# Attention scores and values with the attended sequence innermost, all their products on VectorE, and the four input projections first

## The chip, the cores and the metric

The kernel runs on the 8 cores of one Trainium2 chip. Each core takes its own slice of the work and exchanges nothing with the others. The metric is the device time in microseconds of the slowest core, and the number quoted for a kernel is the median of several runs. The profile shows one execution; its span runs from the first to the last instruction of a core.

## What is computed

The input x is 8 sequences of 1024 steps with 128 features. Two blocks follow one another, each with a residual and a layer norm behind it. Cut to what matters:

```python
# block 1, a linear recurrence: three input projections, a complex scan over the steps, a small MLP, layer norm
u = einsum('btd,edh->ebth', x, W_in) + b_in          # u[0], u[1] drive the scan, u[2] is a skip
h = associative_scan(combine, (lam, gamma * (u[0] + 1j*u[1])), axis=1)
out = h.real @ W_mid[0] - h.imag @ W_mid[1] + u[2] + biases
y = layernorm(gelu(out @ w1 + b1) @ w2 + b2 + out)
x = layernorm(x + y)

# block 2: attention ALONG THE 8 SEQUENCES (S=8 of the input's first axis), then experts
qkv = layernorm(x) @ qkv_weight.T                     # 16 heads of 8, 4 key/value heads, each used by 4 heads
scores = einsum('sbhd,tbhd->bhst', q, k) * scale      # s and t run over the 8 sequences, causal
attn = einsum('bhst,tbhd->sbhd', softmax(scores), v)
h2 = x + attn @ proj.T
l2 = layernorm(h2)
gate = top2(softmax(l2 @ router.T))                   # 8 experts
moe = sum_e gate_e * (gelu(l2 @ w1[e]) @ w2[e])
x = layernorm(x + h2 + moe)
```

## The kernel before, in words

**Tiling.** A core has 128 consecutive steps of all 8 sequences. In the first block the features are on the partitions and the steps run along the free axis; from the first layer norm on, the 128 steps are on the partitions. The 8 sequences fall into two halves, q = 0 (sequences 0 to 3) and q = 1 (4 to 7), and nearly every stage exists once for each half. A half has four PSUM banks, `bank[q][0..3]`.

**Order.** Nothing is scheduled by a planner: each engine runs a list written out by hand at the end of its block (`@block.sync`, `gpsimd`, `vector`, `scalar`, `tensor`), and semaphores tie the lists together. An instruction that waits holds up all that stands behind it in its engine's list.

**Start.** TensorE makes three input projections (`project_in`, two instructions each), then transposes the rotation tables (`transpose_table`) as VectorE finishes them, and sums all earlier steps of the sequences in `prefix(0, j)` and `prefix(1, j)`, j = 0 to 6. The fourth projection, `project_in(1, 1)`, stands behind `prefix(0, 4)`, and waits until VectorE has read the bank that it shares with `project_in(0, 1)` (`rot_done`). VectorE turns the projections in `rotate_in`, enters the prefix sums in `enter`, scans in `scan`. After that come the small MLP and the layer norm of each half.

**Attention.** It doesn't use TensorE for the scores, as only 8 sequences attend to one another at each step. For sequence s, `qk_product` multiplies q of s with the keys of sequences 0 to s into `prod` (128 x 128(s+1) numbers), and `scores_sum` adds up each head's 8 products on VectorE. `scores_shift` takes the maximum over t and subtracts it, ScalarE's `exp_scores` applies the exponential, `softmax` sums over t and divides, `pv_product` multiplies probabilities and values, and `values_sums` adds over t. The products are shared out: `POOL_S = [(0, 1), (4, 5, 6)]` go to GpSimd, `DVE_S = [(2, 3), (7,)]` to VectorE, and VectorE makes all sums. `scores` and the probabilities lie as (s, t, head), `vx` (the values, copied out of PSUM by ScalarE's `evac_qkv` and repeated for each group of heads) as (t, head and d). `values(s)` lies as (head and d, t), so that the sum over t reads neighbours.

**Behind it.** For each half: `transpose_att`, `evac_att`, `project_att`, then on VectorE `residual` (the sum with x1 and the statistics), on GpSimd the rsqrt, on ScalarE `normalise_xh2`, then `transpose_xh2`, `evac_l2`, GpSimd's `split_l2`, `route`, and the experts: `expert_in` (three instructions for each of two parts) and `expert_out` (16 instructions). TensorE's list runs the experts of half 0 first and puts the attention's last steps for half 1 between them: `transpose_att(1)` behind `experts(0, 0, 3)`, `transpose_xh2(1)` behind `experts(0, 4, 5)`. VectorE's `top_logit` and `gate` turn the router's logits into the weights of the experts, which ScalarE's `weigh` needs.

## Time and profile before

| | |
|---|---|
| median of 3 runs | 155.13 us (154.69 to 155.8) |
| profiled execution | 155.12 us |
| its span, slowest core (core 3) | 153.3 us |
| spans of the eight cores | 150.1 to 153.3 us |
| mean granted TensorE clock of the cores | 0.854 to 0.905 |
| busy on the slowest core | PE 120.1, DVE 101.8, ACT 61.6, POOL 58.0 us |

The profiled execution took 1.8 us more than its slowest core's span; that part lies around the instructions. Busy times are sums over stages that are bound by different engines, so they say little without the order in time. All views below are of the slowest core unless another is named.

### The profile page before, as it was taken

What the parts mean: (1) busy time and instruction counts of PE and PEld (TensorE: products, weight loads), DVE (VectorE), ACT (ScalarE), POOL (GpSimd) and SP (SyncE); (2) the same over time, 40 slices, a digit from 0 to 9 for tenths busy, and PEclk for the clock granted to TensorE, in tenths of its full rate; (3) what the DMA queues carried; (4) which work ended last, traced back from release to release, by engine and by line L of the source; (5) the groups of instructions that cost most, each with busy time, mean ns of one, the idle gap of its engine ahead of it and who ended that gap; (6) DMA issues with size and microseconds to landing.
All of it is one profiled execution on the core that took longest, in us unless ns stands there. A gap on an engine that the chain in (4) does not pass through costs nothing.

```text
span 153.3 us, 1835 instructions; the slowest of 8 cores (150.1 to 153.3 us)
## 1 busy us (share of the span) xinstructions
PE 120.1 (78%) x558; PEld 85.6 (56%) x558; DVE 101.8 (66%) x337; ACT 61.6 (40%) x135; POOL 58.0 (38%) x59
## 2 busy tenths in 40 slices
PE   0564999999999974737270499999999999999920
PEld 0312444444444634626150377999889889999920
DVE  2899990789989996768999779923223396003482
ACT  3015011910003148386511855556863157763300
POOL 6000006093000028280994099633755905440011
PEclk9996599999999999555555556999999999999995
DMA  4899999200000000000000000000000000200002
GB/s 69 211 309 312 336 345 325 124 0 0 0 0 4 0 0 2 0 0 0 2 0 0 0 0 4 0 0 0 2 4 0 0 2 4 68 0 0 0 0 68
DMA packets 4041, 8.41 MB, mean 55 GB/s; under 512 B 448, under 2 KB 1472, under 8 KB 3776
## 3 DMA queue, kind: packets, MB, share of 16 engines
q1 hardware_dynamic: 4032, 8.31, 17.6%
q8 instruction: 4, 0.07, 0.2%
q14 instruction: 5, 0.04, 0.1%
HBM read 7.78 MB, written 0.52 MB: 54 GB/s over the span
## 4 chain that ended last, share of the span: by engine, by line
PE 58%; DVE 17%; issue 9%; ACT 9%; POOL 2%; DMA 1%; POOLq 1%; DVEq 0%; ACTq 0%
PE sums L938 17%; PE rest L1040 12%; PE sums L1025 5%; PE rest L954 4%; PE sums L1026 4%; PE sums L1027 4%; DVE scores L574 3%; ACT xprev L804 2%; PE rest L991 2%; DVE prod L222 2%; PE rest L961 1%; DMA vecs<-vecs_dram 1%; DVE etmp L395 1%; DVE prod L232 1%; PE rest L978 1%
## 5 line engine op out<-in xcount | busy, mean ns | idle before, releaser
L1040 PEld LDWEIGHTS rest<-ew,xprev 128*128 128x128 f32 x240 | 29.0, 192 | 1.2
L1040 PE MATMUL rest<-ew,xprev 128*128 128x128 f32 x240 | 29.0, 275 | 0.0
L938 PE MATMUL sums<-xprev,tableT 128*128 128x512 f32 x56 | 27.3, 636 | 0.0
L288 POOL TENSOR_TENSOR rs<-var_eps,minus_half 128x4 f32<-128x4 f32 x10 | 10.1, 1011 | 43.3 <-DVE var_eps L539 43.3
L847 ACT ACTIVATE xprev<-sums 128x512 f32<-128x512 f32 x32 | 18.2, 608 | 12.2 <-PE sums L1027 11.8
L660 DVE SCALAR_TENSOR_TENSOR z<-rest,gates,z 128x128 f32<-128x128 f32 x28 | 8.0, 344 | 20.9 <-PE rest L1040 20.9
L938 PEld LDWEIGHTS sums<-xprev,tableT 128*128 128x128 f32 x56 | 11.2, 208 | 11.9 <-issue 11.9
L1025 PE MATMUL sums<-l_high,ew_low 128*128 128x512 f32 x32 | 14.9, 465 | 0.2 <-POOL l_low L320 0.2
L315 POOL TENSOR_TENSOR z<-z,post 128x512 f32<-128x512 f32 x8 | 10.1, 1269 | 10.5 <-ACT post L839 10.5
L1026 PE MATMUL sums<-l_low,ew_high 128*128 128x512 f32 x32 | 13.5, 422 | 0.0
L1027 PE MATMUL sums<-l_high,ew_high 128*128 128x512 f32 x32 | 13.4, 420 | 0.0
L839 ACT ACTIVATE post<-rest,gates 128x128 f32<-128x128 f32 x32 | 9.1, 369 | 8.1 <-PE rest L1040 6.7
L277 POOL TENSOR_TENSOR drive<-prod 128x512 f32<-128x512 f32 x2 | 2.6, 1292 | 25.0 <-DVE prod L467 25.0
L920 PE MATMUL rest<-xT,win 128*128 128x512 f32 x8 | 5.9, 876 | 5.4 <-DMA xT<-xT_dram 5.4
L232 POOL TENSOR_TENSOR prod<-post,vx 128x128 f32<-128x128 f32 (+4 forms) x5 | 8.4, 1728 | 4.0 <-DVE post L601 4.0
L768 ACT ACTIVATE table<-rest,derived 128x512 f32<-128x512 f32 x2 | 1.4, 687 | 21.1 <-PE rest L954 21.1
L467 DVE SCALAR_TENSOR_TENSOR prod<-rest,vecs,gphase 128x512 f32<-128x512 f32 x8 | 5.5, 744 | 5.1 <-PE rest L920 5.1
L507 DVE CUSTOM_DVE_ANT_0 post<-sums,win,drive 128x256 f32<-128x256 f32 x16 | 7.6, 542 | 1.2 <-DVE drive L496 0.7
L222 POOL TENSOR_TENSOR prod<-qk 128x128 f32<-128x128 f32 (+4 forms) x5 | 7.9, 1608 | 0.0
L1025 PEld LDWEIGHTS sums<-l_high,ew_low 128*128 128x128 f32 x32 | 6.5, 204 | 2.0 <-ACT xprev L847 0.9
L1027 PEld LDWEIGHTS sums<-l_high,ew_high 128*128 128x128 f32 x32 | 6.6, 205 | 1.6
L991 PE MATMUL rest<-attw,state 128*128 128x192 f32 x16 | 5.9, 546 | 2.0 <-ACT state L777 2.0
(163 smaller groups left out, 213.7 us busy)
## 6 DMA issues: line engine op xcount, KB each, us to landing
xprev<-xprev_dram SPq DMA_DIRECT2D x14, 256.0 KB, 9.2
ew<-ew_dram SPq DMA_DIRECT2D x2, 1024.0 KB, 14.8
xT<-xT_dram SPq DMA_DIRECT2D x2, 256.0 KB, 4.9
x_in<-x_dram SPq DMA_DIRECT2D x1, 512.0 KB, 10.4
out<-z SPq DMA_DIRECT2D x4, 128.0 KB, 1.8
mixw<-mixw_dram SPq DMA_DIRECT2D x1, 384.0 KB, 9.6
win<-win_dram SPq DMA_DIRECT2D x1, 192.0 KB, 8.6
attw<-attw_dram SPq DMA_DIRECT2D x1, 164.0 KB, 10.4
```

The lines of the kernel that those rows point to most:

```text
L222: return g.tensor_tensor(o, q, kk, ALU.mult)
L232: return g.tensor_tensor(o, pr, v, ALU.mult)
L288: g.tensor_tensor(rs[:, n, half(q)], var[:, half(q)], minus_half[:], ALU.pow).then_inc(rstd_sem, 1)
L315: g.tensor_tensor(res[:, half(q), :], res[:, half(q), :], by_seq(weighed[:, q, e % 2, :]), ALU.add).then_inc(added, 1)
L839: last = a.activation(weighed[:, q, e % 2, cols(n)], bank[q][2 + e % 2][:, cols(n)], ACT.Copy, scale=gates[:, n, e:e + 1])
L847: a.activation(hT[:, q, e % 2, f, :], bank[q][f], ACT.Gelu_apprx_tanh).then_inc(hT_done, 1)
L938: last = t.matmul(bank[q][part], tableT[:, j, part, :], xprev[:, q, j, :], start=(j == 0), stop=(j == NCH - 1))
L991: last = t.matmul(bank[q][2 + m][:, 256 * k:256 * k + QKV], lnT[:, q, cols(s)], qkv_w, start=True, stop=True)
L1025: t.matmul(bank[q][f], wl, l2_high[:, q, :], start=True, stop=False)
L1026: t.matmul(bank[q][f], wh, l2_low[:, q, :], start=False, stop=False)
L1027: t.matmul(bank[q][f], wh, l2_high[:, q, :], start=False, stop=True).then_inc(h_ps, 1)
L1040: last = t.matmul(moe_bank(q, e, n)[:, cols(n)], hT[:, q, e % 2, f, cols(n)], ew2[:, e, f, :], start=(f == 0), stop=(f == NF - 1))
```

## The change

The scores and probabilities are kept as (s, head, t) and the values as (head and d, t), so that t is innermost everywhere. All products of the attention go to VectorE, and GpSimd makes none. `project_in(1, 1)` moves in front of the table transposes; for that, the second half's projections use two banks of their own, and `mix_skip` and `mlp_in` wait for the rotation that frees theirs. ScalarE's, VectorE's and TensorE's lists are reordered in a few places.

```diff
-        vx = sb("vx", P, NS, NH * HD)
+        vx = sb("vx", P, NH * HD, NS)
-        scores = sb("scores", P, NS, NS, NH)
+        scores = sb("scores", P, NS, NH, NS)
-        u_bank = [(bank[1][2], bank[1][3]), (bank[0][3], bank[1][3])]
+        u_bank = [(bank[1][2], bank[1][3]), (bank[0][2], bank[0][3])]
-        POOL_S = [(0, 1), (4, 5, 6)]
-        DVE_S = [(2, 3), (7,)]
...
         def pv_product(g, s):
             n = s + 1
-            o = values(s).rearrange("p (h d) t -> p t h d", d=HD)
-            pr = probs[s][:, 0:n, :].unsqueeze(3).to_broadcast([P, n, NH, HD])
-            v = vx[:, 0:n, :].rearrange("p t (h d) -> p t h d", d=HD)
+            o = values(s).rearrange("p (h d) t -> p h d t", d=HD)
+            pr = probs[s][:, :, 0:n].unsqueeze(2).to_broadcast([P, NH, HD, n])
+            v = vx[:, :, 0:n].rearrange("p (h d) t -> p h d t", d=HD)
...
@@ gpsimd's list
-            qk_products(0)
-            pv_products(0)
-            qk_products(1)
             rstd_xh2(0)
             split_l2(0)
-            pv_products(1)
             sum_base(0)
...
@@ vector
             def scores_sum(s):
-                return v.tensor_reduce(scores[:, s, 0:s + 1, :].rearrange("p t h -> p (t h)"),
-                                       prod[:, ROW[s]:ROW[s + 1], :].rearrange("p t (h d) -> p (t h) d", d=HD), AX.X, ALU.add)
+                return v.tensor_reduce(scores[:, s, :, 0:s + 1].rearrange("p h t -> p t h"),
+                                       prod[:, ROW[s]:ROW[s + 1], :].rearrange("p t (h d) -> p t h d", d=HD), AX.X, ALU.add)
...
             def scores_shift(q):
                 dve.wait_ge(scores_done, q + 1)
-                ss = scores[:, half(q), 0:HALF * q + HALF, :]
-                link(v.tensor_reduce(smax[:, half(q), :], ss.rearrange("p s t h -> p s h t"), AX.X, ALU.max))
                 n = HALF * q + HALF
-                v.tensor_tensor(all_probs[:, q, :, 0:n, :], ss,
-                                smax[:, half(q), :].unsqueeze(2).to_broadcast([P, HALF, n, NH]), ALU.subtract).then_inc(shift_done, 1)
+                ss = scores[:, half(q), :, 0:n]
+                link(v.tensor_reduce(smax[:, half(q), :], ss, AX.X, ALU.max))
+                v.tensor_tensor(all_probs[:, q, :, :, 0:n], ss,
+                                smax[:, half(q), :].unsqueeze(3).to_broadcast([P, HALF, NH, n]), ALU.subtract).then_inc(shift_done, 1)
...
@@ vector's list
             scores_products(1)
-            scores_sums(1, 0)
-            scores_pool_sum(1, 0)
-            scores_pool_sum(1, 1)
             residual(0)
-            scores_pool_sum(1, 2)
+            scores_sums(1)
             scores_shift(1)
+            top_logit(0)
             softmax(1)
-            top_logit(0)
+            gate(0)
             values_products(1)
-            gate(0)
             values_sums(1)
...
@@ scalar
-                    a.activation(vx[:, t, :].rearrange("p s (r c) -> p s r c", r=REP),
+                    a.activation(vx[:, :, t].rearrange("p (r c) s -> p s r c", r=REP),
...
@@ scalar's list
             normalise_xh(1)
-            normalise_x1(0)
             evac_ln(1)
             exp_scores(0)
+            normalise_x1(0)
             evac_qkv(1)
...
             normalise_xh2(0)
+            evac_l2(0)
             exp_scores(1)
-            evac_l2(0)
...
             normalise_xh2(1)
+            gelu_expert(0, 6)
             evac_l2(1)
-            gelu_expert(0, 6)
...
@@ tensor
-                if part and q:
-                    pe.wait_ge(rot_done, q)
...
             def mix_skip(q):
-                pe.wait_ge(rot_done, 1)
+                pe.wait_ge(rot_done, 2 - q)
...
             def mlp_in(q):
                 pe.wait_ge(outT_done, 2 * q + 1)
-                pe.wait_ge(rot_done, 2)
+                pe.wait_ge(rot_done, 2 - q)
...
@@ tensor's list
             project_in(1, 0)
+            project_in(1, 1)
...
-                if j == 4:
-                    project_in(1, 1)
...
-            experts(0, 4, 5)
+            experts(0, 4, 6)
             transpose_xh2(1)
-            experts(0, 5, 6)
+            expert_in(0, 7)
             route(1)
-            experts(0, 6, NE)
+            expert_out(0, 6)
+            experts(0, 7, NE)
             experts(1, 0, NE)
```

The functions that shared out the products and their semaphores (`qk_pool`, `pv_pool`) go; `scores_products`, `scores_sums`, `values_products` and `values_sums` run over all four sequences of a half.

## Rows read from the trace of the kernel before

**Rows 1.** The page: busy tenths and granted clock in 40 slices of 3.83 us

```profile
POOL 6000006093000028280994099633755905440011
PEclk9996599999999999555555556999999999999995
```

**Rows 2.** The chain that ended last: start us, us, engine, tile, line

```profile
27.08 0.86 PE rest L920 x2
...
80.23 0.61 DVE drive L620
...
89.64 0.79 PE sums L1025
```

**Rows 3.** Spans and mean granted clock of two of the eight cores

```profile
core 1: 150.2 us, clock 0.884
...
core 3: 153.3 us, clock 0.854
```

**Rows 4.** TensorE of core 3 in order: start, us, line, [idle before <-releaser]

```profile
5.44 4.83 PE L920 MATMUL rest<-xT,win 128*128 128x512 f32 x6 [5.44 <-DMA xT<-xT_dram]
13.33 0.44 PE L929 MATMUL sums<-ident,table 128*128 128x128 f32 x1 [3.06 <-issue]
...
20.89 0.27 PE L929 MATMUL sums<-ident,table 128*128 128x128 f32 x1
```

**Rows 5.** The same stretch on core 1

```profile
6.72 5.46 PE L920 MATMUL rest<-xT,win 128*128 128x512 f32 x6 [6.72 <-DMA xT<-xT_dram]
13.32 0.30 PE L929 MATMUL sums<-ident,table 128*128 128x128 f32 x1 [1.14 <-issue]
...
18.19 0.27 PE L929 MATMUL sums<-ident,table 128*128 128x128 f32 x1
```

**Rows 6.** The same stretch on core 5

```profile
19.31 0.27 PE L929 MATMUL sums<-ident,table 128*128 128x128 f32 x1
```

**Rows 7.** The same stretch on core 7

```profile
13.23 0.30 PE L929 MATMUL sums<-ident,table 128*128 128x128 f32 x1 [1.77 <-issue]
```

**Rows 8.** VectorE and ScalarE of core 3, first half of the attention

```profile
66.57 1.16 DVE L222 TENSOR_TENSOR prod<-qk 128x384 f32<-128x384 f32 x2 [2.18 <-ACT vx L785]
69.47 0.58 DVE L590 TENSOR_REDUCE smax<-scores 128x64 f32<-128x256 f32 x1
72.65 1.80 DVE L232 TENSOR_TENSOR prod<-post,vx 128x384 f32<-128x384 f32 x2
74.48 1.66 DVE L614 TENSOR_REDUCE xprev<-prod 128x128 f32<-128x384 f32 x4
...
66.16 0.38 ACT L785 ACTIVATE vx<-rest 128x256 f32<-128x256 f32 x1
```

**Rows 9.** VectorE of core 3, second half of the attention and the gate

```profile
76.06 1.33 DVE L222 TENSOR_TENSOR prod<-qk 128x1024 f32<-128x1024 f32 x1
77.42 1.22 DVE L574 TENSOR_REDUCE scores<-prod 128x128 f32<-128x1024 f32 x1
...
83.44 1.01 DVE L590 TENSOR_REDUCE smax<-scores 128x64 f32<-128x512 f32 x1
...
89.70 0.19 DVE L633 TENSOR_TENSOR rt<-rest,rt 128x32 f32<-128x32 f32 x1
89.81 2.94 DVE L232 TENSOR_TENSOR prod<-post,vx 128x1024 f32<-128x1024 f32 x1
92.58 0.16 DVE L646 TENSOR_REDUCE rt<-rt 128x4 f32<-128x32 f32 x1
...
93.01 1.04 DVE L648 TENSOR_TENSOR ranked<-rt 128x32 f32<-128x32 f32 x1
...
96.92 3.79 DVE L614 TENSOR_REDUCE xprev<-prod 128x128 f32<-128x1024 f32 x4
```

**Rows 10.** TensorE of core 3 at the two visits of half 1 among the experts

```profile
103.03 0.60 PE L978 MATMUL sums<-ident,xprev 128*128 128x128 f32 x4
...
111.44 0.66 PE L978 MATMUL rest<-ident,xprev 128*128 128x128 f32 x4 [0.55 <-ACT xprev L804]
```

More of the change, by code:

```diff
@@ L293, in shift @@
                 g.tensor_tensor(shifts[:, n, half(q)], minus_mean[:, m, half(q)], rs[:, n_rs, half(q)], ALU.mult).then_inc(shift_sem, 1)
-            def qk_products(q):
-                pool.wait_ge(qkv_done, 4 * q + 4)
-                for s in POOL_S[q]:
-                    qk_product(g, s).then_inc(qk_pool, 1)
-            def pv_products(q):
-                pool.wait_ge(probs_done, q + 1)
-                for s in POOL_S[q]:
-                    pv_product(g, s).then_inc(pv_pool, 1)
             def sum_base(q):
@@ L568, in scores_products @@
                 dve.wait_ge(qkv_done, 4 * q + 4)
-                for s in DVE_S[q]:
+                for s in tiles(q):
                     last = qk_product(v, s)
@@ L573, in scores_sum, with scores_sums @@
             def scores_sum(s):
-                return v.tensor_reduce(scores[:, s, 0:s + 1, :].rearrange("p t h -> p (t h)"),
-                                       prod[:, ROW[s]:ROW[s + 1], :].rearrange("p t (h d) -> p (t h) d", d=HD), AX.X, ALU.add)
-            def scores_sums(q, n):
+                return v.tensor_reduce(scores[:, s, :, 0:s + 1].rearrange("p h t -> p t h"),
+                                       prod[:, ROW[s]:ROW[s + 1], :].rearrange("p t (h d) -> p t h d", d=HD), AX.X, ALU.add)
+            def scores_sums(q):
                 dve.wait_ge(qk_dve, q + 1)
-                scores_sum(DVE_S[q][n])
-            def scores_pool_sum(q, k):
-                dve.wait_ge(qk_pool, sum(map(len, POOL_S[:q])) + k + 1)
-                last = scores_sum(POOL_S[q][k])
-                if k == len(POOL_S[q]) - 1:
-                    last.then_inc(scores_done, 1)
+                for s in tiles(q):
+                    last = scores_sum(s)
+                last.then_inc(scores_done, 1)
             def scores_shift(q):
                 dve.wait_ge(scores_done, q + 1)
-                ss = scores[:, half(q), 0:HALF * q + HALF, :]
-                link(v.tensor_reduce(smax[:, half(q), :], ss.rearrange("p s t h -> p s h t"), AX.X, ALU.max))
                 n = HALF * q + HALF
-                v.tensor_tensor(all_probs[:, q, :, 0:n, :], ss,
-                                smax[:, half(q), :].unsqueeze(2).to_broadcast([P, HALF, n, NH]), ALU.subtract).then_inc(shift_done, 1)
+                ss = scores[:, half(q), :, 0:n]
+                link(v.tensor_reduce(smax[:, half(q), :], ss, AX.X, ALU.max))
+                v.tensor_tensor(all_probs[:, q, :, :, 0:n], ss,
+                                smax[:, half(q), :].unsqueeze(3).to_broadcast([P, HALF, NH, n]), ALU.subtract).then_inc(shift_done, 1)
             def softmax(q):
@@ L597, in softmax @@
                 dve.wait_ge(exp_done, q + 1)
-                link(v.tensor_reduce(ssum[:, half(q), :], all_probs[:, q, :, 0:n, :].rearrange("p s t h -> p s h t"), AX.X, ALU.add))
+                pp = all_probs[:, q, :, :, 0:n]
+                link(v.tensor_reduce(ssum[:, half(q), :], pp, AX.X, ALU.add))
                 link(v.reciprocal(srec[:, half(q), :], ssum[:, half(q), :]))
-                pp = all_probs[:, q, :, 0:n, :]
-                v.tensor_tensor(pp, pp, srec[:, half(q), :].unsqueeze(2).to_broadcast([P, HALF, n, NH]), ALU.mult).then_inc(probs_done, 1)
+                v.tensor_tensor(pp, pp, srec[:, half(q), :].unsqueeze(3).to_broadcast([P, HALF, NH, n]), ALU.mult).then_inc(probs_done, 1)
             def values_products(q):
                 dve.wait_ge(probs_done, q + 1)
-                for s in DVE_S[q]:
+                for s in tiles(q):
                     last = pv_product(v, s)
@@ L610, in values_sums @@
                 dve.wait_ge(pv_dve, q + 1)
-                for s in (*DVE_S[q], *POOL_S[q]):
-                    if s in POOL_S[q]:
-                        dve.wait_ge(pv_pool, sum(map(len, POOL_S[:q])) + POOL_S[q].index(s) + 1)
+                for s in tiles(q):
                     last = v.tensor_reduce(att[:, q, cols(s)], values(s), AX.X, ALU.add)
```

13 lines of the change are left out of this document (5 added, 8 removed).

## The prediction

> **What bounds the kernel now.** I read the spans of the cores first, then the chain that ended last, then each engine in order of time. The chain has three parts. To 43 us it is TensorE: from the first table on, the prefix sums run without a gap, and the fourth projection (L920, 0.86 us) lies among them on the chain [rows 2]. From there to 89.64 the chain changes hands between the engines; between 66.57 and 80.2 it is nearly all VectorE's attention for half 0 and its first products for half 1, up to `residual(0)` at 80.23, after which come rsqrt, normalising, transposes and the split. From 89.64, where the first expert product starts [rows 2], TensorE works to the end, and the only wait of note is 0.55 us ahead of `transpose_xh2(1)` [rows 10]. So time is gained in the first two parts if the experts start earlier, in the third if that gap closes; all else about VectorE after 80 us costs nothing as long as TensorE finds its operands.
>
> The second thing to see is the clock. The slowest core is core 3, 3.1 us behind core 1 [rows 3], with the same program. Core 3's granted clock is at the lower level of 1.2 GHz in the fourth and fifth slice [rows 1], and it reaches the transposes ahead of its third group of prefix products at 20.89 us, core 1 at 18.19 [rows 4, 5]: 2.70 of the 3.1 us are lost there. On core 3 TensorE's three projections end at 10.27 and it stands idle for 3.06 us before the tables; on core 1 the data come later, the projections end at 12.18 and the idle time is 1.14 us [rows 4, 5]. Both transposes ahead take 0.44 and 0.30 us, which is the lower and the full clock. Of the eight cores only 1 and 4 keep the full clock through this stretch; the smallest idle time after which it was lost is core 7's, 1.77 us [rows 7]. Core 5, idle nearly as long as core 3 but recovering sooner, is there at 19.31 [rows 6], 1.12 us behind core 1.
>
> **The fourth projection moved (-0.86 us, and the clock).** Two instructions leave the prefix sums: 0.86 us less on the chain [rows 2]. In front they run in core 3's idle 3.06 us [rows 4], before the tables are there, and cost nothing; were that cover gone they would cost up to 1.7 us at the lower clock. They no longer wait for `rot_done`, since their banks are free. `rotate_in(1)` can follow `rotate_in(0)` at once. `mix_skip(0)` and `mlp_in(0)` now wait for the second rotation, which is over some 15 us before they are reached. TensorE's prefix sums have no wait in them, and they have none on core 1 either, which passes them earlier, so the loads are ahead and the whole 0.86 us arrives at VectorE's `enter(1)` and behind.
>
> What is left of the idle time is 3.06 - 0.86 = 2.2 us on core 3, and on core 7 0.9 us, below core 1's 1.14 that kept the clock. By these rows core 7 and its like keep the clock, core 3 is still above 1.77 and may lose it, but it has then worked longer at the full clock before it stands still. I take the middle between its own loss and core 5's, (2.70 + 1.12) / 2 = 1.9, so a gain of 0.8 us for the slowest core; bounds 0 and 2.7. The Trainium skill (TensorE: Matmul & The Clock Gate, What's actually happening) says that the default state is throttled and activity releases it; that the busier core kept its clock agrees with it. Taken strictly it would make the recent work decide and not the gap, and the whole 2.7 us would come back.
>
> **Attention of half 0 (+0.4 us).** The values' copy now writes every eighth word. The trace has no such write on ScalarE; the nearest are no effect (0.38 us for 256 numbers [rows 8]) and VectorE's old value product, which wrote every eighth word at 2.94 / 1024 = 2.9 ns a number against 1.3 for the key product of the same size [rows 9], so +1.6 ns x 256 = 0.4 us. Only the last copy lies on the path. Taken: 0.2, range 0 to 0.4.
> The query-key products are 1280 numbers instead of 896 (two more instructions, for sequences 0 and 1, until now on GpSimd beside them). 896 took 1.16 us [rows 8], so 1280 take 1.7: +0.55.
> The sums read as before. The maximum over t and the sum over t now read neighbours. 256 numbers took 0.58 and 512 took 1.01 us with strides [rows 8, 9]; the sum of neighbours passed 1024 in 1.22 [rows 9], so 256 take 0.42: twice -0.16, and in half 1 twice -0.33. Two operations get an operand repeated along the innermost axis; 32 such numbers took 0.19 us [rows 9], which is no visible cost; the bound above is 0.35 us for both.
> The value products: 1280 instead of 896 numbers, but neighbours. At 1.3 ns they take 1.7 us, against 1.80 [rows 8]: -0.1. If they kept the old 2.0 ns they would take 2.6: +0.8. The Trainium skill (Vector Engine (DVE) Microarchitecture Reference, Measured stream behaviour on trn2) says a port runs at full rate only for runs of two or more adjacent words that start on an 8-byte boundary; steps of 24 words on the output cost 2.50 ns, pairs on an odd word 1.30. The rows' 2.9 and 1.3 ns agree with the first part, and by the second the sequences with an odd number of t would be somewhat dearer, some 0.1 us here and 0.4 in half 1.
> Sum: 0.2 + 0.55 - 0.32 - 0.1 = +0.35; range -0.1 to +1.7. `values_sums(0)`, 1.66 us from 74.48 [rows 8], then ends at about 76.5.
> `scores_products(1)` is now all of 3328 numbers. VectorE's sums of 3328 took 3.79, and at the product's 1.3 ns it is 4.3 [rows 9]; taken 3.9. It ends at 80.4 to 80.8, where `project_att(0)`, 0.35 us later too, delivers. So `residual(0)` starts at 80.6, +0.4, and with it the experts. The moves on ScalarE's list (`exp_scores(0)`, `evac_l2(0)` ahead) take nothing off the path: before, each stood ready in time.
>
> **Attention of half 1 (hidden, with 1 us to spare).** After the statistics of half 0 at 82.8, the sums (3.8) and the shift (1.4) end at 88.0. Then `top_logit(0)` stands in front: VectorE waits for the router until 89.9 (its second instruction was at 89.70 [rows 9], +0.4 with all else), and softmax, queued behind, ends at 92.3 (three operations of 512, 2.0 in sum by the rates above). `gate(0)` took from 92.58 to 96.92, 4.3 us [rows 9]; in it L648 took 1.04 us for 32 numbers where L633 took 0.19, while GpSimd was busy all the time [rows 1, 9]. Without GpSimd's products I take 2.1: gate over at 94.4. Value products 3328 x 1.3 = 4.3 to 98.7, sums 3.8 [rows 9] to 102.5. TensorE reaches `transpose_att(1)` at 103.03 + 0.4 = 103.4 [rows 10]. Hidden, by 0.9 us; it costs whatever it exceeds that, as every expert step stands behind it.
>
> **The experts' order (-0.55 us).** The transposes of half 1 stand 3.2 us later on TensorE's list (one `expert_in`, one `expert_out`), so its gap of 0.55 us [rows 10] closes: the operand was ready at 111.4, TensorE comes at about 114.1. The other moves there keep one step of work between each product and its reader; I cost them at nothing, with up to 0.3 us if ScalarE's `gelu_expert(0, 7)`, now behind `evac_l2(1)`, is late.
>
> **Sum for core 3.** 153.3 - 0.86 + 0.4 - 0.55 = 152.3 without the clock; with 0.8 from the clock 151.5. With the 1.8 us around the span: 153.3. The profiled execution, 155.12, is at the median, so nothing is added.
>
> **The rivals.**
> (a) The clock gives nothing: one of the cores whose data come early still falls to the lower clock as core 3 did. For it: 2.2 us idle against 1.77 lost. Against: more work just before. 155.12 - 1.0 = 154.1; with the dearer copy and operands, 155.0.
> (b) All cores keep the clock: 154.1 - 2.7 = 151.4. For it: the recent work counts, and it has doubled. The rule of the Trainium skill (TensorE: Matmul & The Clock Gate, What's actually happening) ends here.
> (c) Slower: the value products of half 1 stay at the old 2.9 ns on VectorE, because the cost was in the repeated operand or in the engine and not in the output's steps. Then 3328 x 2.9 = 9.6 us to 104.0, sums to 107.8, and TensorE stands 4.4 us before `transpose_att(1)`. With +0.8 in half 0: 154.1 + 0.8 + 4.4 = 159.3. It decides from (4.3 + 0.9) / 3328 = 1.6 ns a number. Against it: key products, same operands' size and all in neighbours, take 1.3 ns.
>
> **How the numbers follow.** Forecast, clock partly regained, 0.50 (own range 152.5 to 154.0); (a) 0.27; (b) 0.14; (c) 0.09. The range leaves out (c)'s upper part and the edge of (b): 151.6 to 155.4. About 1% is what a measurement of this kernel can tell from no change, here 153.6 and 156.7. Faster: (b) and somewhat over two thirds of the forecast's case, 0.50. Slower: 0.08 from (c). Same: 0.42.
>
> **What would show it.** Fourth projection in front: no L920 piece among the prefix sums. Clock: the slices after 11.5 us at full clock, and the cores' spans closer together. Half 0: key products about 1.7 us, value products 1.7, `residual(0)` 0.5 us earlier by the span's clock. Half 1: `gate(0)` about 2 us long, `transpose_att(1)` without a wait. No gap before `transpose_xh2(1)`. The forecast is wrong if value products cost over 1.6 ns a number, if the copy of the values costs over 0.4 us more, or if another engine's list now holds TensorE up in the experts.

## The result, and the profile after it

The changed kernel takes 153.54 us, the median of 19 runs (151.95 to 154.3), against 155.13 us for 19 runs of the kernel before: a ratio of 0.9879, with a 95% interval of 0.9853 to 0.9905. The forecast was 153.3, and the border that it drew between faster and no change 153.6. A second measurement of both (e10) gave 153.01 us and 0.9862 [0.9824, 0.9900]. The profiled execution is the fastest of the 19, 151.95 us, so it is read by its stages and not for its total. Here and below the ratios come from undisturbed runs alone, and can differ a little from the quotient of two medians.

All eight cores of the changed kernel, which are to be read against [rows 3]:

```profile
core 0: 149.4 us, clock 0.876
core 1: 148.3 us, clock 0.898
...
core 3: 149.4 us, clock 0.876
core 4: 149.7 us, clock 0.897
...
core 7: 150.2 us, clock 0.879
```

In the profiles the cores lay 3.2 us apart before and lie 1.9 apart now. That is this one execution: over all those behind the ratios the eight spans lie 2.6 to 2.9 us apart in the kernel before (mean of each set) and 3.5 in the changed one (2.9 in e10). What follows is core 7, now the slowest. From its page, the busy share of GpSimd and the granted clock in 40 slices of 3.75 us, against [rows 1]:

```profile
POOL 6000008910000235500003240433908907530020
PEclk9999999899999998555555559989999999999996
```

TensorE is at the full clock from the first slices to 60 us, where the attention leaves it without work. The lower level in the fourth and fifth slice is gone, on this core. On GpSimd the products are gone between 66 and 97 us, and what is left there is rsqrt, the split and the weighing.

The chain that ended last (start, us of one, engine and line), against [rows 2]:

```profile
40.51 0.86 PE rest L916 x2
...
63.47 1.71 DVE prod L220 x4
...
77.23 0.70 DVE drive L598
...
86.75 0.79 PE sums L995
```

The prefix sums end at 40.51 instead of 43.39. `residual(0)` starts at 77.23 instead of 80.23, and the first expert product at 86.75 instead of 89.64. Nearly all of the 3 us was there before the attention: VectorE's first product begins 3.10 us earlier (63.47 against 66.57), and the stretch from there to `residual(0)` is even somewhat longer than core 3's was: 13.76 us against 13.57, as VectorE's own order has `residual(0)` at 80.14 on core 3.

VectorE on core 7 (start, us in all, line, output and inputs, count; in brackets the idle time ahead and what ended it), against [rows 8, 9]:

```profile
63.47 1.70 DVE L220 TENSOR_TENSOR prod<-qk 128x128 f32<-128x128 f32 x4 [1.97 <-ACT vx L757]
...
66.91 0.42 DVE L571 TENSOR_REDUCE smax<-scores 128x64 f32<-128x256 f32 x1
...
69.77 1.80 DVE L230 TENSOR_TENSOR prod<-post,vx 128x128 f32<-128x128 f32 x4
...
73.18 3.82 DVE L220 TENSOR_TENSOR prod<-qk 128x640 f32<-128x640 f32 x4
77.23 0.69 DVE L598 TENSOR_TENSOR drive<-sums,x_in 128x512 f32<-128x512 f32 x1 [0.23 <-PE sums L971]
...
83.26 0.69 DVE L571 TENSOR_REDUCE smax<-scores 128x64 f32<-128x512 f32 x1
...
86.58 0.19 DVE L610 TENSOR_REDUCE rt<-rest 128x4 f32<-128x32 f32 x1 [1.91 <-PE rest L982]
...
89.24 0.19 DVE L626 TENSOR_TENSOR ranked<-rt 128x32 f32<-128x32 f32 x1
...
90.89 3.83 DVE L230 TENSOR_TENSOR prod<-post,vx 128x640 f32<-128x640 f32 x4
94.75 3.80 DVE L592 TENSOR_REDUCE xprev<-prod 128x128 f32<-128x640 f32 x4
```

This is the attention's whole price. The first group of a kind counts four instructions of 128, 256, 384 and 512 numbers, 1280 in all; the second 3328. The key products of 1280 take 1.70 us, the value products 1.80; the value products of 3328 take 3.83, or 1.15 ns a number, where [rows 9] had 2.9. The maxima fell from 0.58 to 0.42 and from 1.01 to 0.69. L626, the old L648 with its 32 numbers, takes 0.19 us instead of 1.04, and the gate runs from 88.8 to 91.0 us.

On ScalarE the copy that turns the values, against the 0.38 us of [rows 8]:

```profile
62.82 0.62 ACT L757 ACTIVATE vx<-rest 128x256 f32<-128x256 f32 x1
```

And TensorE on core 7, against [rows 10]: no bracket, so no wait, ahead of `transpose_att(1)` or `transpose_xh2(1)`.

```profile
99.54 0.70 PE L948 MATMUL sums<-ident,xprev 128*128 128x128 f32 x4
...
110.87 0.60 PE L948 MATMUL rest<-ident,xprev 128*128 128x128 f32 x4
```

**Three stages over eight cores.** One core can't tell where the time of a slowest-of-eight went, so I took from each core of both profiles three stretches: to the end of the prefix sums; from VectorE's first attention product to `residual(0)`; from TensorE's `transpose_att(1)` to its end. Before: 42.05 us in the mean (40.7 to 43.4); 14.03 (13.57 to 14.72); 43.7 on every core. After: 40.29 (39.84 to 41.81); 13.76 (13.75 to 13.77); 42.96 on cores 0 to 3, 43.4 on cores 4 to 7. So the prefix sums gave 1.8 us, the attention 0.3 and the experts 0.3 to 0.75, in the mean of the cores.

Between the first two lies a stretch that depends on TensorE's clock. Its projection of q, k and v for half 0 (`project_qkv(0)`) takes 1.57 us on the three cores where the granted clock is 1.00 there (1, 2 and 4) and 2.93 where it is 0.50. From the prefix sums' end to `residual(0)` the former take 35.5 us and the latter 36.7 to 36.9. In the kernel before it made little difference: 36.1 us on the one core with 1.57, 36.2 to 36.8 on the others. What ate it there is shown under e1.

### The profile page after: what moved, and what is told of

Read it like the earlier page. It is cut to its first block, busy times and chain, and to the rows that moved or that the text cites. A ratio compares the mean times of both kernels' runs of the same rounds, so it can differ in the third digit from the quotient of the medians.

```text
span 150.2 us, 1835 instructions; the slowest of 8 cores (148.3 to 150.2 us)
## 1 busy us (share of the span) xinstructions
PE 117.1 (78%) x558; PEld 84.1 (56%) x558; DVE 103.6 (69%) x347; ACT 62.2 (41%) x135; POOL 42.0 (28%) x49
## 3 DMA queue, kind: packets, MB, share of 16 engines
q1 hardware_dynamic: 4032, 8.31, 18.1%
## 4 chain that ended last, share of the span: by engine, by line
PE 61%; DVE 15%; issue 9%; ACT 7%; POOL 3%; DMA 1%; POOLq 1%; DVEq 0%; ACTq 0%
PE sums L908 16%; PE rest L1010 14%; PE sums L995 5%; PE rest L924 5%; PE sums L997 4%; PE sums L996 4%; PE sums L971 2%; PE rest L961 2%; PE sums L948 2%; PE rest L931 1%; DMA vecs<-vecs_dram 1%; DVE etmp L379 1%; DVE prod L230 1%; PE rest L916 1%; DVE prod L220 1%
## 5 line engine op out<-in xcount | busy, mean ns | idle before, releaser
L908 PE MATMUL sums<-xprev,tableT 128*128 128x512 f32 x56 | 25.7, 606 | 0.0
L819 ACT ACTIVATE xprev<-sums 128x512 f32<-128x512 f32 x32 | 18.3, 609 | 9.7 <-PE sums L997 9.1
L908 PEld LDWEIGHTS sums<-xprev,tableT 128*128 128x128 f32 x56 | 10.4, 194 | 11.0 <-issue 11.0
L995 PE MATMUL sums<-l_high,ew_low 128*128 128x512 f32 x32 | 14.7, 459 | 0.2 <-POOL l_low L308 0.2
L303 POOL TENSOR_TENSOR z<-z,post 128x512 f32<-128x512 f32 x8 | 10.4, 1303 | 14.7 <-ACT post L811 14.5
L890 PEld LDWEIGHTS rest<-xT,win 128*128 128x128 f32 x8 | 2.2, 292 | 9.7 <-issue 9.7
L220 DVE TENSOR_TENSOR prod<-qk 128x128 f32<-128x128 f32 (+7 forms) x8 | 5.5, 753 | 2.0 <-ACT vx L757 2.0
L996 PEld LDWEIGHTS sums<-l_low,ew_high 128*128 128x128 f32 x32 | 6.5, 203 | 0.7
## 6 DMA issues: line engine op xcount, KB each, us to landing
ew<-ew_dram SPq DMA_DIRECT2D x2, 1024.0 KB, 13.8
```

The costliest lines, as they stand in the source:

```text
L303: g.tensor_tensor(res[:, half(q), :], res[:, half(q), :], by_seq(weighed[:, q, e % 2, :]), ALU.add).then_inc(added, 1)
L819: a.activation(hT[:, q, e % 2, f, :], bank[q][f], ACT.Gelu_apprx_tanh).then_inc(hT_done, 1)
L890: t.matmul(u_bank[q][part], win[:, part, :], xT[:, q, :], start=True, stop=True).then_inc(u_ps, 1)
L908: last = t.matmul(bank[q][part], tableT[:, j, part, :], xprev[:, q, j, :], start=(j == 0), stop=(j == NCH - 1))
L995: t.matmul(bank[q][f], wl, l2_high[:, q, :], start=True, stop=False)
L996: t.matmul(bank[q][f], wh, l2_low[:, q, :], start=False, stop=False)
```

## The experiments

All were timed beside the kernel before, on three chips: the first four on one (before: 154.82 us), e5 to e8 on the second (154.62), e9 to e12 on the third (154.78). Within each set the ratios share the runs of the kernel before.

### e1: the fourth projection in front, and nothing else

```diff
-        u_bank = [(bank[1][2], bank[1][3]), (bank[0][3], bank[1][3])]
+        u_bank = [(bank[1][2], bank[1][3]), (bank[0][2], bank[0][3])]
...
             project_in(1, 0)
+            project_in(1, 1)
...
-                if j == 4:
-                    project_in(1, 1)
```

> The kernel before with one part of the change: the fourth input projection in front, the second half's projections in two banks of their own, and the waits that go with it. Theory (0.86 us off the prefix sums, and about as much again for the slowest core because fewer cores fall to the lower clock ahead of the tables): 1.3 to 2.0 us faster than before, about 153.5, and most cores at full clock from 13 to 20 us. Rival (the clock plays no part, only the two instructions leave the chain): 0.9 us faster, about 154.3, with as many cores at the lower clock as before (six of eight).

Measured: 153.55 us, 0.9905 [0.9868, 0.9943]. The prefix sums end at 40.40 us in the mean of the cores, 1.65 earlier. Five of the eight cores keep the full clock (they reach the transposes of the third group at 18.1 to 18.4 us), where two did. But its spans still lie between 148.7 and 152.0 us: the slowest, core 2, lost the clock in front (20.09). And the stretch of VectorE takes 13.56 to 14.74 us. The three cores with 14.7 are those whose `project_qkv(0)` took 1.57 us, and they lose in the attention most of what this won. Their VectorE waits for GpSimd. The profile of the kernel before has the same wait, here its core 6:

```profile
64.43 1.16 DVE L222 TENSOR_TENSOR prod<-qk 128x384 f32<-128x384 f32 x2 [0.36 <-ACT vx L785]
...
67.32 0.28 DVE L574 TENSOR_REDUCE scores<-prod 128x16 f32<-128x128 f32 x1 [0.55 <-POOL prod L222]
68.00 0.42 DVE L574 TENSOR_REDUCE scores<-prod 128x32 f32<-128x256 f32 x1 [0.40 <-POOL prod L222]
```

```profile
66.68 0.20 POOL L293 TENSOR_TENSOR shifts<-minus_mean,rs 128x4 f32<-128x4 f32 x1
66.83 1.14 POOL L222 TENSOR_TENSOR prod<-qk 128x128 f32<-128x128 f32 x2
```

Core 7 of e1 stands the same 0.55 us there. GpSimd's two products stand behind its rsqrt work for half 1. On core 6 VectorE begins its products at 64.43 and GpSimd only at 66.83 (the second fence), and VectorE stands 0.55 and 0.40 us. On core 3 VectorE begins at 66.57 and GpSimd at 67.14, in time. Six of the eight cores of before wait so; core 3 and core 5 don't. The difference is TensorE's `project_qkv(0)`, first on core 3 (granted clock 0.50), then on core 6 (1.00):

```profile
62.86 2.92 PE L991 MATMUL rest<-attw,state 128*128 128x192 f32 x8 [0.87 <-ACT state L777]
```

```profile
62.08 1.57 PE L991 MATMUL rest<-attw,state 128*128 128x192 f32 x8 [0.87 <-ACT state L777]
```

The later VectorE gets its operands, the less it waits for GpSimd: with 2.85 to 2.93 us for this projection the stretch takes 13.6 us, with 2.05 to 2.52 us 14.0 to 14.6, with 1.57 us 14.7, on every core of before and of e1.

### e2: does TensorE's work ahead of the gap set the clock?

The kernel before with two extra products behind its three projections, which nobody reads.

```diff
             project_in(1, 0)
+            t.matmul(bank[0][2], win[:, 1, :], xT[:, 1, :], start=True, stop=True)
             pe.wait_ge(ident_ready, 1)
```

> The kernel before with the fourth projection where it was, and one extra product of the same size (win x xT into bank[0][2], read by nobody) behind the third projection, in TensorE's idle time ahead of the tables. No instruction leaves the chain, so any gain is the clock's. Theory (clock): 0.5 to 1.2 us faster than before, about 154.3. Rival (no part for the clock): no change, 155.1. A third (the product delays the table transposes on the cores whose data come late): slower by up to 0.3 us.

Measured: 153.82 us, 0.9918 [0.9884, 0.9952]. Nothing was taken off the chain, and the prefix sums end at 40.93 us in the mean, 1.1 earlier. Seven cores reach their third group at 18.3 to 18.65 us; only core 4 is late, at 20.13. Core 2:

```profile
9.90 1.02 PE L1057 MATMUL rest<-xT,win 128*128 128x512 f32 x2
...
13.56 0.30 PE L929 MATMUL sums<-ident,table 128*128 128x128 f32 x1 [2.64 <-issue]
```

It stood idle 2.64 us and kept the full clock behind it: the transpose took 0.30 us, and the third group begins at 18.65. This is no matter of one execution: in the nine behind the ratio the mean of the eight spans is 150.7 us, against 151.7 before. So the work added in front gives the clock, and it gives by itself most of what moving the projection gave. The Trainium skill (TensorE: Matmul & The Clock Gate, What's actually happening) has it that activity releases the clock from a throttled default; the run agrees, with 1.1 us for work that serves nothing else.

It isn't certain to work, though. Two cores of the changed kernel, core 2

```profile
5.46 5.50 PE L890 MATMUL rest<-xT,win 128*128 128x512 f32 x8 [5.46 <-DMA xT<-xT_dram]
...
13.55 0.30 PE L899 MATMUL sums<-ident,table 128*128 128x128 f32 x1 [2.59 <-issue]
```

and core 4:

```profile
5.75 6.42 PE L890 MATMUL rest<-xT,win 128*128 128x512 f32 x8 [5.75 <-DMA xT<-xT_dram]
...
13.60 0.30 PE L899 MATMUL sums<-ident,table 128*128 128x128 f32 x1 [1.42 <-issue]
14.89 3.49 PE L908 MATMUL sums<-xprev,tableT 128*128 128x512 f32 x4
```

The same eight projections; core 2 idle for 2.59 us keeps the clock, core 4 idle for 1.42 loses it in the first prefix group (3.49 us for four products that take about half that at the full clock) and reaches its third group at 20.38. The length of the gap doesn't decide.

### e3: the attention's layout and VectorE alone, old order elsewhere

```diff
-        POOL_S = [(0, 1), (4, 5, 6)]
-        DVE_S = [(2, 3), (7,)]
-        vx = sb("vx", P, NS, NH * HD)
+        vx = sb("vx", P, NH * HD, NS)
```

(with the rest of the change's attention code and its place in the lists of VectorE, ScalarE and GpSimd)

> The kernel before with the attention's part alone: new layout, all products on VectorE, and the reordering of ScalarE's and VectorE's lists in that stage; projections and the experts' order as before. Theory (it costs the two more products of half 0 and the dearer copy of the values, less the faster maxima): residual of half 0 0.3 us later, total 0.2 to 0.4 us slower, about 155.4; the attention of half 1 stays hidden. Rival (the layout and the free GpSimd are what gained): 0.5 to 1.0 us faster, about 154.4.

Measured: 154.1 us, 0.995 [0.9922, 0.9979]. The edit is faster by some 0.8 us, where the prediction had it 0.35 slower. Between the first product and `residual(0)` lie 13.44 to 13.79 us on all cores, against 13.57 to 14.72. Core 1:

```profile
64.61 1.70 DVE L220 TENSOR_TENSOR prod<-qk 128x128 f32<-128x128 f32 x4 [1.60 <-ACT vx L757]
```

Every core now has about the length that only cores 3 and 5 had, which didn't wait for GpSimd. Over the eight cores that is 0.35 us in the mean and up to 0.9 for the one that waited longest. The mean of the eight spans agrees, over all executions behind the ratio: 151.3 us against 151.7. The rest of the 0.8 (with 0.4 to either side) is in the slowest core alone, and its cause isn't shown. The attention of half 0 is the prediction's failed step.

### e4: the experts' order alone

```diff
-            experts(0, 4, 5)
+            experts(0, 4, 6)
             transpose_xh2(1)
-            experts(0, 5, 6)
+            expert_in(0, 7)
             route(1)
-            experts(0, 6, NE)
+            expert_out(0, 6)
+            experts(0, 7, NE)
```

> The kernel before with the experts' order alone: the transposes of half 1's attention output one expert_in and one expert_out later, router of half 1 behind expert_in(0, 7), ScalarE's gelu of expert 6 ahead of evac_l2(1). Theory: TensorE's 0.55 us gap closes, 0.5 us faster, about 154.6. Rival (another wait takes its place): no change, 155.1.

Measured: 153.72 us, 0.9918 [0.9882, 0.9955]. From `transpose_att(1)` to the end all eight cores take 42.96 us against 43.7: 0.75, in place of the 0.55 of the gap. The transposes of core 4 have no wait in front:

```profile
112.28 0.60 PE L978 MATMUL rest<-ident,xprev 128*128 128x128 f32 x4
```

Of the other 0.2 us the transposes themselves give 0.06 (0.60 against the 0.66 of [rows 10]); where the rest lies stays open.

**The parts and the whole.** By their ratios the parts save 0.95%, 0.5% and 0.8%, together 2.2%; the change saves 1.2 to 1.4%. The half-widths are some 0.4% each, so part of the difference can be chance. The spans that stand on record for every execution show where the rest is. By the mean of the eight cores the parts save 1.80, 0.44 and 0.96 us, together 3.2, and the whole 2.7 (e10: 149.07 against 151.80), with some 0.3 us of uncertainty: nearly the sum. But the time of a kernel is its slowest core's, and that core lies 1.2 to 1.4 us behind the mean in the kernel before and 1.7 to 1.8 in the changed one. e1 alone has 1.8, too, e3 1.1 and e4 1.2. So the cores gain nearly what the parts promise, and the slowest of them gains less. Its granted clock is 0.87 in the mean of the executions, that of all cores 0.885, but so it was before; in which stage it falls back further now stays open.

### e5: the changed kernel with the products shared as before

```diff
+        POOL_S = [(0, 1), (4, 5, 6)]
+        DVE_S = [(2, 3), (7,)]
...
-                for s in tiles(q):
+                for s in DVE_S[q]:
                     last = qk_product(v, s)
```

(and the same for the value products; GpSimd's four calls back in its list, the sums waiting for them)

> The changed kernel with the products shared out as before (GpSimd sequences 0, 1 and 4, 5, 6; VectorE 2, 3 and 7), all else as changed: new layout, orders, projections first. Theory (on a core whose TensorE has the full clock in the projection of q, k and v, VectorE is early and then waits for GpSimd's products up to 1.15 us; on the others sharing saves VectorE 0.55 us for the key products and 0.6 for the value products): from VectorE's first product to residual of half 0 12.6 us on slow-clock cores and up to 13.8 on the others against 13.76 changed; total 0 to 0.6 us faster than the changed kernel, about 153.2 on the scale where before is 155.1. Rival (GpSimd also slows VectorE's own instructions, and its late value products for half 1 reach transpose_att(1)): 0.5 us slower than the changed kernel or more.

Measured: 152.79 us, 0.9893 [0.9852, 0.9934], no different from the changed kernel. VectorE reaches `residual(0)` after 12.1 to 12.9 us on six cores, 0.9 to 1.6 us less than the changed kernel's 13.76; on the other two, with the full clock in `project_qkv(0)`, it takes 13.87. From the experts' start to `transpose_att(1)`, though, all eight take 14.1 to 14.2 us, against 12.7 to 13.8. VectorE loses the time in half 1, here core 0:

```profile
87.42 1.53 DVE L647 TENSOR_TENSOR ranked<-rt 128x32 f32<-128x32 f32 x1
...
89.40 1.41 DVE L651 COPY winners<-top 128x8 f32<-128x8 f32 x1
...
91.54 1.39 DVE L655 TENSOR_TENSOR gates<-ranked,losers 128x32 f32<-128x32 f32 x1
92.85 2.35 DVE L233 TENSOR_TENSOR prod<-post,vx 128x1024 f32<-128x1024 f32 x1
```

```profile
99.09 0.33 PE L969 MATMUL sums<-ident,xprev 128*128 128x128 f32 x1 [0.93 <-DVE xprev L613]
```

Two operations of 32 numbers and a copy of 8 take 1.4 to 1.5 us, and sequence 7's 1024 value products in the new layout 2.35, against 1.22 in the changed kernel. The gate's reduction, reciprocal and MAX8 operations stay at 0.15 to 0.18 us. The Trainium skill (SBUF — State Buffer, Who interferes with whom) says that VectorE and GpSimd share a pair of ports which one instruction holds to its end, while the other stands still; a 32-number operation that takes 1.53 us beside GpSimd's products and 0.19 without them agrees. So the change's move to VectorE is worth nothing that this measurement can tell: it pays for the products itself, and gets back the gate and an undisturbed pass over half 1.

### e6: the changed kernel in the old layout

All products on VectorE, t outermost as before.

```diff
-            o = values(s).rearrange("p (h d) t -> p h d t", d=HD)
-            pr = probs[s][:, :, 0:n].unsqueeze(2).to_broadcast([P, NH, HD, n])
-            v = vx[:, :, 0:n].rearrange("p (h d) t -> p h d t", d=HD)
+            o = values(s).rearrange("p (h d) t -> p t h d", d=HD)
+            pr = probs[s][:, 0:n, :].unsqueeze(3).to_broadcast([P, n, NH, HD])
+            v = vx[:, 0:n, :].rearrange("p t (h d) -> p t h d", d=HD)
```

> The changed kernel with the old layout: scores and probabilities as (s, t, head), values as (t, head and d), all products on VectorE alone. Theory (the old value product's 2.9 ns a number is the output's stride): value products of half 0 2.5 us instead of 1.80, of half 1 8 to 9.6 us instead of 3.83, TensorE waits 3 to 5 us before transpose_att(1), total 157.5 to 159 on the scale where before is 155.1. Rival (the 2.9 ns was GpSimd running beside it): value products about as long as in the changed kernel, total 0.3 us slower than it.

Measured: 155.48 us, 1.0072 [1.0045, 1.0099], about 2% behind the changed kernel. Core 2, the slowest:

```profile
91.17 7.39 DVE L230 TENSOR_TENSOR prod<-post,vx 128x640 f32<-128x640 f32 x4
```

```profile
102.45 0.33 PE L948 MATMUL sums<-ident,xprev 128*128 128x128 f32 x1 [3.08 <-DVE xprev L592]
```

3328 value products take 7.39 us, 2.2 ns a number, where the new layout needs 3.83. TensorE then stands before `transpose_att(1)`, 0.8 to 3.1 us by core. That is rival (c)'s mechanism made real, past the 1.6 ns a number from which (c) decides: layout and move need each other.

Not all of the 2.2 ns is the layout's. In the old layout the output of sequence s is written in steps of s + 1 words, 8 for sequence 7, the product of [rows 9]. That product takes 2.06 and 2.08 us on cores 0 and 4 and 3.12 to 3.15 on the other six. What differs is GpSimd's addition of the weighed experts beside it. Core 0, VectorE and GpSimd:

```profile
94.29 2.06 DVE L230 TENSOR_TENSOR prod<-post,vx 128x1024 f32<-128x1024 f32 x1
```

```profile
94.25 3.12 POOL L303 TENSOR_TENSOR z<-z,post 128x512 f32<-128x512 f32 x1 [7.53 <-ACT post L811]
```

and core 3:

```profile
94.10 3.15 DVE L230 TENSOR_TENSOR prod<-post,vx 128x1024 f32<-128x1024 f32 x1
```

```profile
93.98 1.27 POOL L303 TENSOR_TENSOR z<-z,post 128x512 f32<-128x512 f32 x1 [7.51 <-ACT post L811]
```

On either core one of the two takes its bare time and the other is held up. So I read the 2.9 ns of [rows 9], where GpSimd was multiplying, as 2.0 ns of VectorE's own (2.06 us for 1024 numbers) and 0.9 of standing still for GpSimd; the new layout needs 1.2 (1.22 us). The Trainium skill (Vector Engine (DVE) Microarchitecture Reference, Measured stream behaviour on trn2) has 2.50 ns for a step of 24 words on the output; this step of 8 words took 2.0 here.

### e7 to e9: what the first four suggest

e7 is the changed kernel with GpSimd making the products of sequences 0 and 1 of half 0 only, and starting before its rsqrt for half 1, so that it isn't late. Half 1 stays on VectorE.

```diff
+        POOL_S = [(0, 1), ()]
+        DVE_S = [(2, 3), (4, 5, 6, 7)]
...
-                rstd_x1(q)
+                if q == 0:
+                    rstd_x1(q)
+            qk_products(0)
+            rstd_x1(1)
+            pv_products(0)
```

> The changed kernel with GpSimd taking sequences 0 and 1 of half 0 alone (keys and values), its products ahead of the rsqrt of half 1's x1 in its list; half 1 all on VectorE. Theory (the products come in time when nothing stands before them): VectorE's first product to residual of half 0 12.7 us instead of 13.76, total 0.9 us faster than the changed kernel, about 152.6 on the scale where before is 155.1. Rival (residual then waits for project_att, or the later x1 of half 1 is waited for): 0.4 us faster or less.

Measured: 152.51 us, 0.9822 [0.9770, 0.9875]. The stretch is 13.13 us on five of the eight cores (12.8 to 13.3 on the others), 0.63 less than the changed kernel's, and not the 12.7 hoped for:

```profile
62.79 1.42 DVE L223 TENSOR_TENSOR prod<-qk 128x384 f32<-128x384 f32 x2 [1.95 <-ACT vx L778]
```

VectorE's 896 key products take 1.42 us beside GpSimd's instead of the 1.16 of [rows 8]: started together, they get in each other's way.

e8 is the changed kernel with six extra products, read by nobody, between `project_att(0)` and `transpose_xh2(0)`, where TensorE waits for the layer norm and the clock is at the lower level.

```diff
             project_att(0)
+            for _ in range(3):
+                t.matmul(bank[0][3], win[:, 0, :], xT[:, 0, :], start=True, stop=True)
             transpose_xh2(0)
```

> The changed kernel with three extra products (win x xT into bank[0][3], read by nobody) on TensorE between project_att(0) and transpose_xh2(0), where it stood idle for 5.5 us. Nothing leaves the chain. Theory (the experts then start at the full clock instead of 2.4 to 5.7 us later): first expert product to transpose_att(1) about 12 us instead of 12.7 to 13.8, total 1.0 to 1.8 us faster than the changed kernel. Rival (ScalarE's table load and gelu bound the first experts at either clock): no change or under 0.4 us. A third (the extra products overrun the idle time): slower.

Measured: 152.66 us, 0.9834 [0.9784, 0.9885]. From `residual(0)` to the experts' start it takes 9.05 us instead of 9.5, and from there to `transpose_att(1)` 12.5 to 12.6 us on five cores and 13.3 to 13.7 on three, instead of 12.7 to 12.8 on four and 13.6 to 13.8 on four. The clock was won and lost again, here on core 0 (stretch, then for PE, PEld, DVE, ACT and POOL the busy us and the count, then the granted clock):

```profile
84.00:86.00 2.00, 0.98 (x7) 0.84 (x7) 1.30 (x5) 1.57 (x4) 1.67 (x2) 0.99 0.00 0
86.00:88.00 2.00, 2.00 (x6) 1.59 (x5) 1.86 (x6) 1.45 (x3) 0.83 (x1) 0.50 0.00 0
```

> The changed kernel with both edits that gained: GpSimd takes sequences 0 and 1 of half 0, and three extra products that nobody reads fill TensorE's idle time before transpose_xh2(0). Theory (the two act in different stages and add up): 0.3 us to 0.9 us faster than either, 1.3 to 2.5 us faster than the changed kernel, 151.3 on the scale where before is 155.1. Rival (both gain by letting the slowest core off, and the second finds nothing left): as either alone, 152.6.

e9 has both edits: 151.48 us, 0.9726 [0.9684, 0.9768], a ratio that rests on three executions. Neither e7 nor e8 is clear of the changed kernel's interval (0.9853 to 0.9905) by itself; together they are, and the second edit takes nothing from the first.

### e10 to e12: the yardstick, and more of the same

> The changed kernel unaltered, on the same chip as the others of this group, as their yardstick: ratio to before 0.985 to 0.991.

e10 is the changed kernel again, beside e9, e11 and e12: 153.01 us, 0.9862 [0.9824, 0.9900].

e11 is e9 with two more products, around `route(0)`, so that TensorE doesn't fall idle just ahead of the experts.

```diff
             transpose_xh2(0)
+            t.matmul(bank[1][0][:, 0:256], win[:, 0, :], xT[:, 0, 0:256], start=True, stop=True)
             route(0)
+            t.matmul(bank[1][0], win[:, 0, :], xT[:, 0, :], start=True, stop=True)
```

> As e9, with two more products that nobody reads: 256 columns between transpose_xh2(0) and route(0), 512 columns between route(0) and the first expert product, where TensorE stood idle about 0.9 and 1.0 us. Theory (the clock granted by the first three is lost again just as the experts start, as in the trace of e8; with less idle time it is kept, so first expert product to transpose_att(1) is near 12 us instead of 12.6): 0.3 to 0.6 us faster than e9. Rival (gelu and the products' own length bound that stretch, and the extra products now delay the first expert): 0 to 0.4 us slower than e9.

Measured: 149.81 us, 0.9707 [0.9666, 0.9747], the lowest of all. Core 2 keeps the clock into the experts:

```profile
84.00:86.00 2.00, 1.94 (x7) 0.94 (x7) 1.90 (x5) 1.60 (x3) 2.00 (x2) 1.00 0.00 0
86.00:88.00 2.00, 1.91 (x9) 1.25 (x8) 1.83 (x12) 1.55 (x4) 0.10 (x1) 1.00 0.00 0
```

From the experts' start to `transpose_att(1)` it takes 11.4 us on four cores and 12.4 to 12.6 on the others, where 12 was expected of all. On two of those others, cores 4 and 5, the added products also delay the experts' start, which comes 10.2 us behind `residual(0)` instead of 9.05; that is the rival's mechanism, on part of the cores. Against e9 nothing is gained that shows: the ratios are 0.2% apart. That e11 beats the changed kernel, by 0.9707 / 0.9862 or 1.6%, is clear of both intervals.

e12 is e9 with one more product behind the input projections, as in e2.

```diff
             project_in(1, 1)
+            t.matmul(bank[1][1], win[:, 1, :], xT[:, 1, :], start=True, stop=True)
```

> As e9, with one more product that nobody reads ahead of the table transposes, behind the four projections. Theory (cores whose data come early no longer stand idle over 2 us there, so none falls to the lower clock): 0.3 to 0.8 us faster than e9. Rival (on the cores whose data come late it ends after the first table is there, and delays the prefix sums by up to 0.9 us): no gain or slower than e9.

Measured: 150.67 us, 0.9728 [0.9692, 0.9765]. All eight cores keep the clock in front, and the spans are 147.3 to 147.8 us, nearly equal; but its ratio is e9's. A steadier clock in front brought nothing measurable more. On two cores (1 and 3) the added product ended after the first table was there, and they start it 0.7 us late.

## Why the prediction was right, and where it was wrong

**The total** came out at 153.54 against 153.3, inside the forecast's own range, with the fourth projection and the clock as the largest gain, as forecast. Part of the hit is luck. Measured singly, the three parts save 1.5, 0.8 and 1.3 us (with some 0.6 to either side each), together 3.5, where the prediction had 1.66, -0.4 and 0.55, together 1.8. Two of them so came out better than forecast, one of these with the other sign, and this was made up for, as far as it isn't chance, by something that the prediction had the other way round: it expected the cores' spans closer together, and over all executions they lie further apart (e4, the parts and the whole). The range of 151.6 to 155.4 left out (b)'s own 151.4 and all of (c)'s 159.3, not only their edges.

**The fourth projection: right.** No piece of L920's kind lies among the prefix sums, and they end 1.8 us earlier in the mean of the cores (1.65 in e1), against 0.86 + 0.8 predicted. What was wrong is the reason by which I sized the clock: I compared idle times and took a line near core 7's 1.77 us. Cores idle for 2.59 and 2.64 us kept it and one idle for 1.42 lost it; the work ahead of the gap moved it (e2), though that work had only grown by a third, from six instructions to eight, and not doubled as rival (b) had it. The middle between two rivals was a good number from a poor argument. Neither (a) nor (b) came: five of the eight cores keep the clock in front in e1's profile, seven in the changed kernel's.

**Attention of half 0: the failed step, +0.35 predicted, -0.8 us measured for the edit alone (e3), -0.4 in the mean of the cores.** Each price in it was near: copy +0.24 (predicted 0.2), key products 1.70 (1.7), maxima -0.16 (-0.16), value products 1.80 (1.7). Against core 3 of before they sum to +0.43: the copy, and 0.19 for the stretch, 13.76 against 13.57. But I read the wait for GpSimd from core 3 alone, the slowest core, where there is none, because its TensorE made the projection of q, k and v at the lower clock and VectorE began late. On six of the others VectorE stood up to 0.95 us for GpSimd's two products. So the edit costs the cores with the lower clock there some 0.4 us (the copy and the stretch) and saves those with the full clock, from the prefix sums to `residual(0)`, 0.6 (36.1 before, 35.5 after). Why the slowest core gains more than the mean does stays open. Sequence 0 with its single t cost 0.39 us for its values against 0.29 for its keys; the others with an odd number of t showed no price of their own: 3328 value products took 3.83 us, the same as the key products' 3.82.

**Attention of half 1: right, with one term too dear.** The value products took 3.83 us instead of 4.3 (for the same 3328 numbers of the key products the prediction had taken 3.9, and they took 3.82); the gate 2.2 us (from 88.82 to 90.98), against 2.1; the attention is ready at 98.55, before TensorE comes at 99.54. The margin was 1.0 against 0.9 predicted. The prediction put all of the 1.6 ns between old value product and key product down to the output's steps. By e6 they are about half of it: 0.8 (2.0 - 1.2), and 0.9 (2.9 - 2.0) is GpSimd's share.

**The experts' order: right in kind, mis-sized.** The gap of 0.55 us closed, and 0.75 were won (e4). The moves on ScalarE's list cost nothing.

**Rival (c)** was rightly named as what the change hangs on. It didn't come, since neither the repeated operand nor the engine set the price; in the old layout it comes (e6), and costs some 3 us (1.0072 against 0.9879), not the 6 that (c) gave, because without GpSimd's products the 3328 numbers cost 1.9 ns each on two cores (6.32 us) and 2.2 on the rest, and not 2.9.

## What to carry to other kernels

Where the time is the slowest of several cores, read each wait on all of them: here the slowest core had none of a wait that six others had, and the part was forecast with the wrong sign. Then look at the mean of the cores beside the slowest: here the mean core gained 2.7 us and the slowest 2.1 (e10). Moving work from a helper engine to a busy one can be free if the helper's work slows or holds up the busy one; price it with the helper silent, and change the layout along with it. Idle TensorE stretches ahead of dense work can be filled with products that nobody reads, where the profile shows the lower clock behind them: 1.1 us in front (e2), and 1.6% with the half-0 split beside it (e11).

## What the hardware showed

- **A clock that is neither level.** In the changed kernel's profile cores 4 to 7 all have a granted clock of 0.81 from about 98 to 103 us, cores 0 to 3 don't. Core 7, then core 3 at the same time:

```profile
98.00:100.00 2.00, 2.00 (x18) 2.00 (x17) 0.55 (x1) 0.43 (x1) 0.81 (x1) 0.81 0.00 0
```

```profile
98.00:100.00 2.00, 2.00 (x19) 1.98 (x18) 0.02 (x1) 0.94 (x2) 1.27 (x1) 1.00 0.00 0
```

  It is the only difference seen behind the 0.4 to 0.5 us by which these cores take longer from `transpose_att(1)` to the end (43.4 against 42.96). The Trainium skill (TensorE: Matmul & The Clock Gate, Seeing it yourself) names a third state of 13/16, or 0.81, for a whole die; that all four cores of one die have it at once, and none of the other, agrees. The same page has it hold while the load lasts; here it was over at about 103 us, with TensorE busy on to 143. No other profile of these runs shows it.
- **A strided write on ScalarE.** 256 numbers written every eighth word took 0.62 us, next to each other 0.38 (before, and again in e6): about 0.95 ns more a number.
- **Small operations beside GpSimd.** Copies and two-operand operations of 8 to 32 numbers on VectorE took 1.04 to 1.53 us while GpSimd was multiplying, 0.17 to 0.19 otherwise. Not every one does: L633 of [rows 9] took 0.19 with GpSimd at work, and the gate's reduction and reciprocal never took more than 0.18.
- **Who waits.** VectorE's product of 1024 numbers and GpSimd's addition of 512 a partition, beside each other: 2.06 and 3.12 us on one core, 3.15 and 1.27 on another (e6).
